# Finer interleaving of the value projection with the attention scores, and a later place for the scaling of the values

## What was changed

A unit of the value projection holds four matmuls where it held eight, so that there are eight units and they go out behind the scores of key tiles 0 to 3 and no longer of 0 and 1 alone. The scaling of the values of a pair of tiles is moved into a function, `emit_vs`, and is added to the program two tiles later than before (after `jt` 3, 5, ..., 15, and the last one behind the loop).

```diff
-                        unit = []
-                        for d in range(DT):
-                            unit.append(lambda tt=tt, d=d, s=s: g.add(
...
-                        if s == 1:
-                            unit.append(lambda tt=tt: g.add(
...
-                        vunits.append(unit)
+                        for dh in range(2):
+                            unit = []
+                            for d in range(dh * 4, dh * 4 + 4):
+                                unit.append(lambda tt=tt, d=d, s=s: g.add(
...
+                            if s == 1 and dh == 1:
+                                unit.append(lambda tt=tt: g.add(
+                                    "vector", lambda e, tt=tt: e.tensor_copy(
+                                        vh[hb][:, tt * 1024:(tt + 1) * 1024],
+                                        ps_o[:, tt * 1024:(tt + 1) * 1024]),
+                                    reads=[B_pso], writes=[B_projT]))
+                            vunits.append(unit)
...
+            def emit_vs(bj):
+                jo = 2 * bj + 1
+                g.add("vector", lambda e, bj=bj: e.tensor_tensor(
+                    ssum[:, 2 * bj:2 * bj + 2],
...
+                    reads=[B_sp[jo - 1], B_sp[jo]], writes=[B_ssum[bj]])
+                g.add("vector", lambda e, bj=bj: e.reciprocal(
+                    srec[:, 2 * bj:2 * bj + 2], ssum[:, 2 * bj:2 * bj + 2]),
+                    reads=[B_ssum[bj]], writes=[B_srec[bj]])
+                g.add("vector", lambda e, bj=bj: e.tensor_tensor(
...
+                    reads=[B_projT, B_srec[bj]], writes=[B_vsb[bj]])
...
                 if jt % 2 == 1:
-                    bj = jt // 2
-                    g.add("vector", lambda e, bj=bj: e.tensor_tensor(
-                        ssum[:, 2 * bj:2 * bj + 2],
...
-                    push_out(bj)
+                    push_out(jt // 2)
+                    if jt >= 3:
+                        emit_vs((jt - 3) // 2)
+            emit_vs(7)
             drain_out(len(pend))
```

More of the change, by code:

```diff
@@ L560, in attn_head @@
-                        if s == 1:
-                            unit.append(lambda tt=tt: g.add(
[L562 to L565, removed]
-                        vunits.append(unit)
+                        for dh in range(2):
+                            unit = []
+                            for d in range(dh * 4, dh * 4 + 4):
+                                unit.append(lambda tt=tt, d=d, s=s: g.add(
+                                    "tensor", lambda e, tt=tt, d=d, s=s: e.matmul(
+                                        ps_o[:, tt * 1024 + s * 512:
+                                             tt * 1024 + (s + 1) * 512],
+                                        hs(d, c0 + tt * 128, c0 + (tt + 1) * 128),
+                                        wv[:, d * 1024 + s * 512:
+                                           d * 1024 + (s + 1) * 512],
+                                        start=(d == 0), stop=(d == DT - 1)),
+                                    reads=[B_hT[d], B_w["wv"]], writes=[B_pso]))
+                            if s == 1 and dh == 1:
[5 more added lines that the diff above has]
+                            vunits.append(unit)
@@ L583, in drain_out @@
                     pend.pop(0)[1]()
+            def emit_vs(bj):
+                jo = 2 * bj + 1
+                g.add("vector", lambda e, bj=bj: e.tensor_tensor(
+                    ssum[:, 2 * bj:2 * bj + 2],
+                    spart[:, 4 * bj:4 * bj + 4:2],
+                    spart[:, 4 * bj + 1:4 * bj + 4:2], op=ALU.add),
+                    reads=[B_sp[jo - 1], B_sp[jo]], writes=[B_ssum[bj]])
[3 more added lines that the diff above has]
+                g.add("vector", lambda e, bj=bj: e.tensor_tensor(
+                    bass.AP(sb["projT"], 2048 + bj * 128,
+                            [[2 * C, 128], [1024, 2], [1, 128]]),
+                    bass.AP(sb["projT"], bj * 128,
+                            [[2 * C, 128], [1024, 2], [1, 128]]),
+                    srec[:, 2 * bj:2 * bj + 2].unsqueeze(2)
+                    .broadcast_to([128, 2, 128]), op=ALU.mult),
+                    reads=[B_projT, B_srec[bj]], writes=[B_vsb[bj]])
             for jt in range(16):
```

## What the kernel has to compute

```python
def attn(x, Mq, Mk, Mv):                 # H = 8, K = 64, C = 2048
    q = (x @ Mq).reshape(B, H, C, K)
    k = (x @ Mk).reshape(B, H, C, K)
    v = (x @ Mv).reshape(B, H, C, -1)    # 128 wide
    scores = jnp.einsum('bhik,bhjk->bhij', q, k) * SCALE
    w = jax.nn.softmax(scores, axis=2)   # over i, the queries
    return jnp.einsum('bhij,bhjv->bhiv', w, v).reshape(B, C, -1)

x = x + attn(layernorm(x), Mq, Mk, Mv)   # x: 16 x 2048 x 1024
x = x + ffn(layernorm(x), ...)           # base product plus a gated low-rank term
```

## Baseline

| | before |
|---|---|
| time, median of 2 runs | 1449.69 us (1449.04 to 1450.34) |
| the profiled execution's own time | 1450.13 us |
| its span | 1448.3 us |
| TensorE busy | 1135.9 us (78%) |
| ScalarE busy | 568.6 us (39%) |
| VectorE busy | 490.6 us (34%) |
| GpSimd busy | 155.8 us (11%) |
| ScalarE idle before an exponential from `ps_a` (line 603) | 302.9 us |
| ScalarE idle before an exponential from `ps_b` (line 603) | 46.6 us |
| granted TensorE clock, mean over the cores' spans | 0.952 to 0.963 |

### Its profile

How to read it: one execution, slowest core, us unless ns; L and a number is a source line. 1 busy time by engine, 2 the same in 40 slices (tenths; PEclk the granted TensorE clock), 3 DMA queues, 4 the chain that set the end, 5 groups by cost and what they waited for, 6 DMA issues and landing times.

```text
span 1448.3 us, 15429 instructions; the slowest of 8 cores (1436.3 to 1448.3 us)
## 1 busy us (share of the span) xinstructions
PE 1135.9 (78%) x5286; PEld 530.5 (37%) x5371; DVE 490.6 (34%) x846; ACT 568.6 (39%) x1078; POOL 155.8 (11%) x160
## 2 busy tenths in 40 slices
PE   2656788888898888855998588888889888885597
PEld 0223344342443434312443334434254343432243
DVE  0155233232332323183334723223233231318342
ACT  0103563737367284501001175364736728460100
POOL 3420002000100200102026000200010020010200
PEclk9888999999999999997999999999999999999799
DMA  9920000000000000000352000000000000000013
GB/s 191 223 56 1 0 1 1 0 1 0 1 1 1 0 1 1 1 0 1 146 204 116 0 1 1 1 0 1 1 0 1 1 0 1 1 0 0 1 73 160
DMA packets 4318, 43.15 MB, mean 30 GB/s; under 512 B 1042, under 2 KB 1298, under 8 KB 1682
## 3 DMA queue, kind: packets, MB, share of 16 engines
q1 hardware_dynamic: 2738, 33.69, 6.2%
q0 software_dynamic: 1504, 8.46, 3.7%
HBM read 33.82 MB, written 16.78 MB: 35 GB/s over the span
## 4 chain that ended last, share of the span: by engine, by line
PE 56%; ACT 17%; DVE 15%; issue 7%; DMA 3%; another core or an unknown queue 1%; POOL 1%; DVEq 0%; ACTq 0%; SPq 0%; POOLq 0%
ACT s_ET L603 16%; PE ps_o L574 8%; PE ps_a L461 7%; PE ps_o L552 7%; DVE s_hT L428 5%; PE ps_b L595 5%; PE ps_b L399 4%; PE ps_a L595 4%; PE ps_a L399 4%; PE ps_a L789 4%; PE ps_b L789 4%; PE ps_b L485 3%; DMA s_xT<-x 3%; DVE s_hT L431 3%; DVE s_qdup L467 1%
## 5 line engine op out<-in xcount | busy, mean ns | idle before, releaser
L603 ACT ACTIVATE s_ET<-ps_a 128x1024 bf16<-128x1024 f32 x256 | 262.2, 1024 | 302.9 <-PE ps_a L595 295.8
L603 ACT ACTIVATE s_ET<-ps_b 128x1024 bf16<-128x1024 f32 x256 | 261.3, 1021 | 46.6 <-PE ps_b L595 46.5
L574 PE MATMUL ps_o<-s_ET,s_projT 128*128 128x512 bf16 x994 | 256.5, 379 | 14.1 <-DVE s_projT L626 12.6
L395 POOL TENSOR_TENSOR s_xsq<-s_xT 128x512 bf16<-128x512 f32 x128 | 132.4, 1046 | 1114.1 <-DVE s_xT L640 973.4
L574 PEld LDWEIGHTS ps_o<-s_ET,s_projT 128*128 128x128 bf16 x1024 | 98.3, 97 | 138.7 <-issue 21.8
L618 DVE TENSOR_TENSOR s_ssum<-s_spart 128x2 f32<-128x2 f32 x128 | 20.4, 160 | 374.4 <-ACT s_ET L603 374.4
L416 ACT ACTIVATE s_lns<-s_lns,s_epsb 128x512 f32<-128x512 f32 x16 | 11.5, 722 | 298.4 <-DVE s_lns L413 298.4
L552 PE MATMUL ps_o<-s_wv,s_hT 128*128 128x512 bf16 x448 | 105.8, 379 | 15.5 <-DVE s_projT L562 15.5
L461 PE MATMUL ps_a<-s_hT,s_wqd 128*128 128x256 bf16 x960 | 112.0, 276 | 3.3 <-DVE s_m_b L407 2.9
L399 PE MATMUL ps_a<-s_xT,s_onesm 128*128 128x512 f32 x128 | 73.6, 660 | 47.9 <-DMA s_xT<-x 37.4
L461 PEld LDWEIGHTS ps_a<-s_hT,s_wqd 128*128 128x128 bf16 x960 | 94.5, 99 | 21.2 <-issue 7.6
(11 more groups left out here) (125 smaller groups left out, 1006.2 us busy)
## 6 DMA issues: line engine op xcount, KB each, us to landing
s_xT<-x SPq DMA_DIRECT2D x8, 2048.0 KB, 16.6
y<-s_xT SPq DMA_DIRECT2D x8, 2048.0 KB, 7.0
s_wqd<-wqd POOLq DMA_DIRECT2D x1, 2048.0 KB, 25.4
s_wv<-wv POOLq DMA_DIRECT2D x1, 2048.0 KB, 55.8
s_wwt<-wwt POOLq DMA_DIRECT2D x1, 2048.0 KB, 73.9
s_wk<-wk POOLq DMA_DIRECT2D x1, 1024.0 KB, 37.0
s_wp<-wp POOLq DMA_DIRECT2D x1, 512.0 KB, 77.3
s_wdp<-wdp POOLq DMA_DIRECT2D x1, 256.0 KB, 78.0
```

What stands on the lines that cost most here:

```text
L395: g.add("gpsimd", lambda e, d=d, c0=c0, i=i: e.tensor_tensor(xsq[i][:], xs(d, c0, c0 + 512), xs(d, c0, c0 + 512), op=ALU.mult), reads=[B_x ...
L574: "tensor", lambda e, j2=j2, vcol=vcol, s=s: e.matmul(ps_o[:, s * 512:(s + 1) * 512], vs[0][:, vcol:vcol + 128], ET[j2 % 4][:, s * 512:(s ...
L603: g.add("scalar", lambda e, pbuf=pbuf, jt=jt, ihf=ihf: e.activation(ET[jt % 4][:, ihf * 1024:(ihf + 1) * 1024], pbuf[:], AF.Exp, bias=0.0, ...
```

## Timing with the edit

Change in run time: +1.9%.

The changed kernel took 1478.3 us (median of 9 runs) against 1450.55 us before (median of 8): a ratio of 1.0187, 95% interval 1.0176 to 1.0199. The medians contain a few executions in which one die ran disturbed; the ratio leaves them out. By this ratio it is slower by 27 us.

The account below looks back on a forecast made before the run. The prediction took TensorE to bound a head before its fifth key tile and ScalarE from there on. 14 heads x 0.85 us gave 12 us, about 0.8% slower: 1461.5 us, range 1453 to 1467.

Parts of the forecast that it names:

- the direction: Whole kernel: the change was predicted to make it slower, by about 0.8%.
- the shift: Start of key tile 4 in each of 14 heads: first output matmul and exponential 0.85 us later.
- the last value matmul is issued four score pairs later, about 1.7 us: Before tile 4: eight more score matmuls ahead of the last value matmul start the second copy about 1.7 us later.
- the copy and scaling then stand open and tile 4 moves by 0.85 us per head: Before tile 4: nothing hides second copy and scaling; first output matmul waits until 270.39 against 269.54, 0.85 us later.
- the later place of the scaling costs nothing: Later scaling of the values: ready long before its use, so its new place adds nothing.
- the stretch bound by ScalarE keeps the shift: From the fifth key tile on: exponentials bound the head, ScalarE busy 16.53 of 17.00 us, so 0.85 us remains.
- the sum 14 x 0.85 = 12 us: Whole kernel: 0.85 us later in each of 14 heads gives 12 us, about 0.8% slower.
- within 2% of the time before: Whole kernel: time changes by no more than 2% either way, chance 0.94.

## Looking back

### Why the prediction was wrong: the direction and the shift held, but the wait also halved TensorE's clock

The main cause, in one sentence: cutting the value projection into fours leaves VectorE's second copy (of the second half of the values, out of `ps_o`) and the scaling behind it with no other work of TensorE beside them, so TensorE waits 2.34 us once in each of 14 heads, and in 12 of them it then works at 1.2 GHz for a while instead of 2.4 (mean granted clock 0.55 and 0.59 over the next 3.4 us in the first two). The number that shows it: with that wait filled by ten unneeded matmuls per head, and nothing else different, the kernel took 1464.11 us instead of 1478.3. Before the change it took 1450.55 us.

The sum, read on the slowest core of each profile over the 14 touched heads, from the first exponential of a head to its last: 540.7 us before, 552.4 with the wait filled, 566.4 after the change. So 11.7 us are the later start of tile 4 (key tile 4, the fifth) and 14.0 us the lowered clock, of 29.2 us between the spans (1477.5 less 1448.3). The remaining 3.5 us lie outside these stretches. The largest parts are 1.2 us ahead of head 0, 1.2 us in head 8 and 1.5 us between heads 1 and 2, and in each of these places the lowered clock lasted longer on this core than on the core of the kernel before. Such falls differ from core to core in the kernel before too, so these 3.5 us are not shown to come from the change.

- **That the last value matmul is issued four score pairs later, about 1.7 us: right.** In head 2 the second copy starts 11.14 us after the head's first exponential (273.02 less 261.88) against 9.41 before (266.42 less 257.01), 1.73 us later.
- **That the copy and scaling then stand open and tile 4 moves by 0.85 us per head: right, to 0.01 us.** The first output matmul starts 2.24 us after the copy's start (275.26 less 273.02 in head 2), and in the two heads where the clock stays up tile 4's exponential comes 14.93 us after the head's first, against 14.09.
- **That the later place of the scaling costs nothing: right.** With the scaling moved and the value projection left in blocks of eight the kernel took 1450.61 us, ratio 0.9999 (0.9989 to 1.0009).
- **That the stretch bound by ScalarE keeps the shift: right** where the clock holds. With the wait filled, tile 4's exponential to the last took 342.5 us over the 14 heads, against 342.2 before. In the changed kernel it took 345.8, since the lowered clock reaches into that stretch.
- **The step that failed: the sum 14 x 0.85 = 12 us, which priced the wait only by when the next matmul starts.** It took every matmul behind the wait at full speed and put the cost of the clock at nothing, without a word on it. That held in this stretch of the kernel before, where the clock was 1.00 in all 14 heads and TensorE's waits there were 1.04 to 1.47 us. The prediction never worked out how long TensorE would now idle (2.34 us), nor asked what the clock does after that. In the changed kernel the score pairs behind the wait are 0.85 us apart in place of 0.43, and these output matmuls and score pairs stand ahead of the exponentials of tiles 4 and 5. That is 14.0 us over 12 heads, 1.2 us each: more than the shift that was counted.

The time still came out within 2% of the time before (ratio 1.0187), as the prediction had thought likely at 0.94. That is luck: a second cost, larger than the 12 us of its sum, was not in it.

The trace of the kernel before held the warning, at the end of a head. Windows of that kernel (core 2) from the drain of head 3 on, and the timeline row of the wait:

```profile
355.00:358.00 3.00, 0.84 (x4) 0.20 (x2) 2.05 (x1) 0.00 (x0) 0.00 (x0) 1.00 0.00 0
358.00:361.00 3.00, 2.53 (x5) 1.06 (x6) 0.24 (x1) 0.00 (x0) 2.62 (x3) 0.78 0.00 0
361.00:364.00 3.00, 3.00 (x6) 1.21 (x5) 0.00 (x0) 0.00 (x0) 1.52 (x3) 0.66 0.00 0
```

```profile
358.38 1.10 PE L399 MATMUL ps_b<-s_xT,s_onesm 128*128 128x512 f32 x2 [2.54 <-DVE s_xT L640]
```

A wait of 2.54 us, and behind it a clock of 0.78 and 0.66 and, at 359.89, an f32 pair of 1.91 us, where the same pair takes 1.02 at full clock. The same wait at the end of head 1 was followed by 1.00:

```profile
232.00:236.00 4.00, 1.52 (x4) 0.71 (x5) 2.25 (x1) 0.00 (x0) 1.61 (x2) 1.00 0.00 0
236.00:240.00 4.00, 4.00 (x12) 1.65 (x11) 0.00 (x0) 0.00 (x0) 4.00 (x5) 1.00 0.00 0
```

So the fall is not certain, but on this core, the slowest, it followed seven of the eight waits of this kind. Over all eight cores it followed 37 of 64, from 7 of 8 on the slowest core (span 1448.3 us) to 1 of 8 on the fastest (1436.3 us). A sum with it would have been 12 us plus up to 14 heads x 1.2 us, or 29 us; the 1.2 us is known only from the changed kernel.

The page "TensorE: Matmul & The Clock Gate" of the Trainium skill says (section "Part 1: The HAM clock gate") that the gate leaves the clock at half or full, 1.2 or 2.4 GHz, and that matmuls of 512 columns follow each other at 426.7 and 215.7 ns. The traces agree: two such matmuls advance by 0.85 us behind the wait and by 0.43 elsewhere. Its section "HAM oscillation — how this bites in real kernels" tells of a kernel that waits about 3 to 5 us for a DMA after each burst of matmuls and starts every burst at half speed. The traces agree in kind, and here a wait of 2.34 us was enough in 12 of the 14 heads.

Two rivals fall. A cost of the finer cut itself does not show: with only the second half of the projection cut (six units) the kernel took 1449.39 us, ratio 0.9992 (0.9982 to 1.0001), and with all cuts but a filled wait (1464.11 us) the clock part vanished. A cost of the moved scaling is excluded by the 1450.61 us of the kernel with that part alone. And shortening the wait is enough: with all cuts, but the scores of tile 4 issued ahead of the waiting output matmuls, the wait there was 1.26 us, the clock stayed at 1.00 behind it and the kernel took 1453.9 us, ratio 1.0021 (1.001 to 1.0031). This run shortens both the longest single wait and TensorE's idle time in that stretch as a whole; which of the two counts is not shown.

The gain that the finer cut might have brought is visible, and it makes up for part of the wait: ScalarE's gap between a head's first exponentials went from 1.04 to 0.18 us, and the exponentials of tiles 2 and 3 came earlier. In the kernel before, TensorE waited for ScalarE ahead of both score pairs of tile 3:

```profile
268.11 0.59 PE L595 MATMUL ps_a<-s_qdup,s_kzO 128*128 128x512 bf16 x2 [0.93 <-ACT s_ET L603]
...
269.11 0.59 PE L595 MATMUL ps_b<-s_qdup,s_kzO 128*128 128x512 bf16 x2 [0.41 <-ACT s_ET L603]
```

In the changed kernel these two waits are gone, and the one of 2.35 us for VectorE stands in their place. That is why it moves tile 4 by 0.85 us and not by its whole length. TensorE has the same amount of work ahead of tile 4 in either order.

What stays open is why the same wait was followed by a fall in 12 heads and not in heads 4 and 12. It is no accident of one core: heads 4 and 12 kept the full clock on all eight cores of this execution, and on each core 10 to 12 of the 14 heads fell.

### What to carry to other kernels

Spreading filler work thinner moves its end later; before doing so, look at what the last piece feeds (here a copy and a scaling of 2.24 us) and keep that much independent work behind it. When a change opens a wait of TensorE, work out its full length, not only its excess over the old schedule, look in the trace for what the granted clock does after waits of that length, and price the work behind it at both speeds. Where a wait can't be avoided, put independent matmuls into it: here two score pairs moved into it brought a wait of 2.34 us down to 1.26 and the loss from 27 us to 3.

### What the runs showed of the hardware that was not expected

- Waits of 2.34 us between dense stretches were enough for a fall of the granted clock in 12 of 14 cases on the slowest core and in 89 of 112 on all eight. Waits of 1.04 to 1.47 us in the same part of a head, before the change, and of 1.26 us in the same place, in the kernel with six units and in the one with tile 4's scores first, were followed by 1.00 every time.
- Extra TensorE work made the kernel faster: 140 added matmuls of 0.216 us each, 30 us of busy time, brought 14 us.
- The lowered clock cost the kernel more (14.0 us) than the later start of tile 4 (11.7 us), though the stretch behind it is bound by ScalarE when the clock is full.
- In the kernel before, the spans of the eight cores differ by 12 us (1436.3 to 1448.3 us) though all run the same program. The slowest core has a fall of the clock behind seven of its eight waits of 2.54 us at the end of heads, the fastest behind one.
